# The negated row maxima of the second attention: where they are split into two bf16 parts, and when they are turned

**Trace summary.** How to read it: one execution, slowest core, us unless ns; L and a number is a source line. 1 busy time by engine, 2 the same in 40 slices (tenths; PEclk the granted TensorE clock), 3 DMA queues, 4 the chain that set the end, 5 groups by cost and what they waited for, 6 DMA issues and landing times.

```text
span 216.2 us, 3792 instructions; the slowest of 8 cores (211.5 to 216.2 us)
## 1 busy us (share of the span) xinstructions
PE 191.0 (88%) x1436; PEld 142.7 (66%) x1436; DVE 146.2 (68%) x355; ACT 109.7 (51%) x223; POOL 29.1 (13%) x31
## 2 busy tenths in 40 slices
PE   0298999999999999999988997989999999999960
PEld 0276888787796979878977985744544444755740
DVE  0505756887866677686778575899787897462373
ACT  2409956456425452352401534657768676585432
POOL 8100292000000660000000030570000000000000
PEclk9999999999999999999999999999999999999997
DMA  2992089200020399106000015022100000000002
GB/s 53 314 250 112 0 216 309 87 3 2 9 91 0 70 122 127 73 3 235 8 5 0 0 46 103 0 63 58 30 1 5 2 2 4 1 0 3 0 0 97
DMA packets 9057, 13.51 MB, mean 62 GB/s; under 512 B 1232, under 2 KB 6032, under 8 KB 9040
## 3 DMA queue, kind: packets, MB, share of 16 engines
q1 hardware_dynamic: 8480, 12.88, 24.0%
q0 software_dynamic: 128, 0.26, 0.4%
q10 hardware_dynamic: 432, 0.13, 0.3%
HBM read 9.57 MB, written 0.52 MB: 47 GB/s over the span
## 4 chain that ended last, share of the span: by engine, by line
PE 61%; DVE 26%; DMA 5%; ACT 3%; issue 3%; DVEq 0%; SPq 0%; ACTq 0%
PE ps_PJ L329 20%; DVE rowmax L1059 13%; PE ps_OA L615 5%; PE ps_S L329 4%; PE ps_S L408 4%; PE ps_T L329 4%; DMA arena<-in_w_vg 3%; PE ps_OA L442 3%; PE ps_OB L442 3%; DVE state L931 3%; PE ps_OB L421 2%; DMA arena<-arena 2%; PE ps_T L414 2%; PE ps_OB L439 2%; DVE arena L920 2%
## 5 line engine op out<-in xcount | busy, mean ns | idle before, releaser
L1059 DVE TENSOR_REDUCE rowmax<-ps_S 128x1 f32<-128x512 f32 x43 | 28.1, 682 | 5.1 <-PE ps_S L581 3.9
L865 ACT ACTIVATE arena<-ps_T 128x512 f32<-128x512 f32 x33 | 18.7, 604 | 3.6 <-PE ps_T L604 3.5
L581 PE MATMUL ps_S<-keys_area,arena 96*128 96x512 bf16 x43 | 16.1, 382 | 0.9 <-DMA arena<-arena 0.4
L736 ACT ACTIVATE arena<-ps_PJ 128x512 f32<-128x512 f32 x16 | 9.7, 606 | 13.2 <-PE ps_PJ L329 13.2
L604 PE MATMUL ps_T<-arena,keys_area 98*128 98x256 bf16 x86 | 15.8, 273 | 0.3 <-ACT arena L865 0.3
L1059 DVE TENSOR_REDUCE rowmax<-ps_PJ 128x1 f32<-128x512 f32 x21 | 14.3, 682 | 2.1 <-PE ps_PJ L581 1.6
L329 PE MATMUL ps_PJ<-ta_hi,wqk_hi 128*128 128x512 f32 x32 | 14.1, 439 | 0.9 <-DVE wqk_lo L915 0.9
L920 DVE SCALAR_TENSOR_TENSOR arena<-arena 128x512 f32<-128x512 f32 x16 | 11.1, 692 | 4.3 <-ACT arena L737 4.1
L615 PE MATMUL ps_OA<-arena,v 128*32 128x256 f32 x176 | 12.9, 386 | 0.0
L329 PE MATMUL ps_PJ<-ta_hi,wqk_lo 128*128 128x512 f32 x32 | 12.6, 394 | 0.0
L329 PE MATMUL ps_PJ<-ta_lo,wqk_hi 128*128 128x512 f32 x32 | 12.6, 392 | 0.0
(11 more groups left out here) (252 smaller groups left out, 518.4 us busy)
## 6 DMA issues: line engine op xcount, KB each, us to landing
keys_area<-arena SPq DMA_DIRECT2D x12, 128.0 KB, 5.7
arena<-arena SPq DMA_DIRECT2D x22, 64.0 KB, 2.7
keys_area<-in_w_vg SPq DMA_DIRECT2D x2, 512.0 KB, 8.4
keys_area<-in_w_qk SPq DMA_DIRECT2D x2, 512.0 KB, 10.0
arena<-in_w_out SPq DMA_DIRECT2D x2, 512.0 KB, 5.8
arena<-in_dft SPq DMA_DIRECT2D x1, 768.0 KB, 5.6
arena<-in_x_turned SPq DMA_DIRECT2D x2, 256.0 KB, 6.4
arena<-in_w_vg SPq DMA_DIRECT2D x2, 256.0 KB, 7.1
```

The source lines that it names most:

```text
L581: pe.matmul(ps[bank][:], qs[0:STACK, h, t * P:(t + 1) * P], ks[0:STACK, h, :], start=True, stop=True).then_inc(full_dve[bank], 1)
L736: act.activation(e_part[:, side, :], ps[PJ[side]][:], ACT.Exp)
L865: act.activation(probs[n % 3][:, 2 * jj:2 * jj + 2, :], ps[bank][:].rearrange("p (h t) -> p h t", h=2), ACT.Exp).then_inc(evacuated[bank], 1)
L1059: dve.tensor_reduce(dst, ps[bank][:], X, ALU.max).then_inc(evacuated[bank], 1)
```

**Old kernel.**

| | before |
|---|---|
| time, median of 3 (lowest, highest) | 218.33 us (217.31, 218.56) |
| span of the profiled execution, slowest core | 216.2 us |
| spans of the 8 cores | 211.5 to 216.2 us |
| busy TensorE, VectorE, ScalarE, GpSimd | 191.0, 146.2, 109.7, 29.1 us |
| granted TensorE clock, mean of dies 0 and 1 | 0.996, 0.994 |
| TensorE, VectorE busy in 140 to 150 us | 9.24, 9.51 of 10 us |
| TensorE, VectorE busy in 160 to 170 us | 9.74, 8.62 of 10 us |

**Computes.**

```python
# per core: x, ctx (512, 256), fp32
x = layernorm(x + gated_linear_attention(x))          # 16 heads of 64
q, k, v = heads(x @ W_q + b_q), heads(ctx @ W_k + b_k), heads(ctx @ W_v + b_v)   # 16 heads of 16
score = einsum('hqd,hkd->hqk', q, k) / sqrt(16)
attn = softmax(score, axis=-1)                        # subtracts each query's maximum over 512 keys
x = layernorm(x + merge(attn @ v) @ W_o + b_o)
x = layernorm(x + real(ifft(fft(x) @ w)) + bias)
```

**Change tried.** GpSimd, and not ScalarE and VectorE, makes the two bf16 parts, out of the maxima and before they are turned. TensorE turns both in one go (8 columns a tile, a bf16 product with a bf16 identity), and ScalarE copies all 8 rows, negated, in one instruction; VectorE's instruction L1064 is gone. For group 0 the turn stands behind unit 10 where it stood behind unit 9; for group g from 1 on it stands at the end of step 4g-4, behind the weighings of that step, where it stood before them. GpSimd splits group 0 behind its addition of the output bias to `xw` (L311) and ahead of `mix_lo` (L315), the others behind both. The sync and gpsimd blocks are moved behind the tensor block, for the semaphore counts, which moves no instruction.

```diff
-        mrow = sb("mrow", [4, 2, 2, HALF], BF16)
+        row_parts = sb("row_parts", [P, NG, 2, 2, 4], BF16)
+        ident_half = sb("ident_half", [P, P], BF16)
+        mrow = sb("mrow", [8, 2, HALF], BF16)
-        MAXIMA_AFTER = {8 * grp + 9: grp for grp in range(NG)}
-        SECOND_AFTER = {8: 0, **{8 * grp + 10: grp for grp in range(1, NG)}}
+        FIRST_MAXIMA_AFTER = 10
+        MAXIMA_STEPS = {4 * grp - 4: grp for grp in range(1, NG)}
# tensor
             def max_rows(grp):
-                bank, use = unit_use[8 * grp + 7]
-                pe.wait_ge(evacuated[bank], use)
+                pe.wait_ge(rows_parted, grp + 1)
                 claim(OB)
+                maxima_use[grp] = uses[OB]
                 for i in range(2):
-                    last = pe.transpose(ps[OB][0:4, i * P:(i + 1) * P], rowmax[:, grp, i, :], ident)
+                    last = pe.matmul(ps[OB][0:8, i * P:(i + 1) * P], row_parts[:, grp, i].rearrange("p s h -> p (s h)"),
+                                     ident_half[:], start=True, stop=True, skip_group_check=True)
                 last.then_inc(full_act[OB], 1)
...
             for i in range(AHEAD):
-                query_unit(i)
+                scores_by_query(i)
+                if i == FIRST_MAXIMA_AFTER:
+                    max_rows(0)
...
                     weigh(n - 2)
                     weigh(n - 1)
+                if n in MAXIMA_STEPS:
+                    max_rows(MAXIMA_STEPS[n])
# sync
             def stack_maxima(grp):
                 u, g = divmod(grp, 4)
-                for part, ready in enumerate((mrow_first, mrow_ready)):
+                sp.wait_ge(evacuated[OB], maxima_use[grp])
+                for part in range(2):
                     row = STACK + part
-                    sp.wait_ge(ready, grp + 1)
-                    sp.dma_start(qs[row:row + 1, 4 * g:4 * g + 4, u * HALF:(u + 1) * HALF], mrow[:, grp % 2, part, :]
-                                 ).then_inc(mrow_landed[grp % 2], 16)
+                    sp.dma_start(qs[row:row + 1, 4 * g:4 * g + 4, u * HALF:(u + 1) * HALF],
+                                 mrow[4 * part:4 * part + 4, grp % 2, :]).then_inc(mrow_landed[grp % 2], 16)
# gpsimd
+            pool.wait_ge(ident_landed, 16)
+            pool.tensor_copy(ident_half[:], ident).then_inc(filled, 1)
...
             pool.tensor_tensor(xw[:], xw[:], bo_rows[:].unsqueeze(1).to_broadcast([P, NT, C]), ALU.add
                                ).then_inc(biased, 1)
             pool.wait_ge(biased, 1)
+            def part_maxima(grp):
+                bank, use = unit_use[8 * grp + 7]
+                pool.wait_ge(evacuated[bank], use)
+                after(pool.tensor_copy(row_parts[:, grp, :, 0, :], rowmax[:, grp]))
+                pool.tensor_tensor(row_parts[:, grp, :, 1, :], rowmax[:, grp], row_parts[:, grp, :, 0, :], ALU.subtract
+                                   ).then_inc(rows_parted, 1)
+                pool.wait_ge(rows_parted, grp + 1)
+            part_maxima(0)
             pool.wait_ge(mix_hi_done, 1)
             pool.tensor_tensor(mix_lo[:].rearrange("p k c -> p (k c)"), mix_whole,
                                mix_hi[:].rearrange("p k c -> p (k c)").bitcast(F32), ALU.subtract).then_inc(mix_lo_done, 1)
+            for grp in range(1, NG):
+                part_maxima(grp)
# scalar
-                    act.activation(mrow[:, grp % 2, 0, :], ps[OB][0:4, 0:HALF], ACT.Copy, scale=-1.0
-                                   ).then_inc(mrow_first, 1)
+                act.activation(mrow[:, grp % 2, :], ps[OB][0:8, 0:HALF], ACT.Copy, scale=-1.0).then_inc(evacuated[OB], 1)
...
                 if kt == 0 and grp > 0:
                     keep_sums(grp - 1)
+                if n in MAXIMA_STEPS:
+                    max_rows(MAXIMA_STEPS[n])
# vector
-                if i in SECOND_AFTER:
-                    grp = SECOND_AFTER[i]
-                    seen["mrow"] += 1
-                    dve.wait_ge(mrow_first, seen["mrow"])
-                    after(dve.scalar_tensor_tensor(mrow[:, grp % 2, 1, :], ps[OB][0:4, 0:HALF], -1.0,
-                                                   mrow[:, grp % 2, 0, :], ALU.mult, ALU.subtract))
-                    dve.sem_inc(evacuated[OB], 1)
-                    dve.sem_inc(mrow_ready, 1)
```

More of the change, by code:

```diff
@@ L141, in decoder_kernel @@
         normed_by_act = sem("normed_by_act")
-        mrow_first = sem("mrow_first")
-        mrow_ready = sem("mrow_ready")
+        rows_parted = sem("rows_parted")
         mrow_landed = [sem(f"mrow_landed_{n}") for n in range(2)]
@@ L213, in decoder_kernel @@
         block = stack.enter_context(nc.Block())
[L214 to L257, removed]
-                for part, ready in enumerate((mrow_first, mrow_ready)):
-                    row = STACK + part
-                    sp.wait_ge(ready, grp + 1)
-                    sp.dma_start(qs[row:row + 1, 4 * g:4 * g + 4, u * HALF:(u + 1) * HALF], mrow[:, grp % 2, part, :]
-                                 ).then_inc(mrow_landed[grp % 2], 16)
[L263 to L316, removed]
@@ L317, in _ @@
+        unit_use, maxima_use = {}, {}
         @block.tensor
@@ L569, in _ @@
             spectrum(1, 1, 0)
-            unit_use = {}
             def scores_by_query(i):
@@ L649, in _ @@
             pe.wait_ge(rows_landed, 32)
-            pe.wait_ge(filled, 7)
+            pe.wait_ge(filled, 8)
             for i in range(AHEAD):
-                query_unit(i)
+                scores_by_query(i)
+                if i == FIRST_MAXIMA_AFTER:
+                    max_rows(0)
                 if i == 0:
@@ L671, in _ @@
                     scores_by_key(n, jj)
-                    query_unit(AHEAD + 2 * n + jj)
+                    if AHEAD + 2 * n + jj < UNITS:
+                        scores_by_query(AHEAD + 2 * n + jj)
                 if n == len(STEPS) - 1:
@@ L714, in _, with load, wait_split, stack_term @@
             mix(1)
+        @block.sync
+        def _(sp):
+            def load(n):
+                sp.dma_start(pieces[n][2], pieces[n][3]).then_inc(raw_landed[n], 16)
+            def wait_split(n):
+                sp.wait_ge(w_hi_done, n + 1)
+                sp.wait_ge(w_lo_done, n + 1)
+            for n in range(XT0, VG2):
+                load(n)
+            sp.dma_start(ident_mask[:], consts).then_inc(ident_landed, 16)
+            wait_split(VG1)
+            for n in (VG2, VG3, QK2, QK3):
+                load(n)
+            wait_split(QK1)
+            sp.dma_start(land[:], x).then_inc(x_landed, 16)
+            def stack_term(n, parts, part, dst, landed):
+                sp.dma_start(dst[n * HD:(n + 1) * HD], parts[:, part]
+                             ).then_inc(landed, 16)
+            sp.wait_ge(k_part_ready, 2)
+            load(OUT0)
+            wait_split(OUT0)
+            load(OUT1)
+            wait_split(QK3)
+            for m in range(2):
+                for n, (part, _query_part) in enumerate(TERMS):
+                    stack_term(n, parts_k[m], part, ks[:, 8 * m:8 * m + 8], keys_stacked[m])
+            wait_split(OUT1)
+            load(QO)
+            wait_split(QO)
+            for m in range(2):
+                sp.wait_ge(keys_stacked[m], ALL_TERMS)
+            sp.dma_start(w_spec, w_spec_in).then_inc(four_landed, 16)
+            sp.dma_start(table, dft).then_inc(four_landed, 16)
+            def stack_queries(u, m):
+                ts = slice(u * HALF, (u + 1) * HALF)
+                sp.wait_ge(q_first_ready, 2 * u + m + 1)
+                for n, (_key_part, part) in enumerate(TERMS):
+                    if u == m == 0 and part == 1:
+                        continue
+                    if part > 0:
+                        sp.wait_ge(q_part_ready[u][m], 1)
+                    stack_term(n, parts_q[m][:, :, ts], part, qs[:, 8 * m:8 * m + 8, ts], queries_stacked[u][m])
+            def stack_maxima(grp):
+                u, g = divmod(grp, 4)
+                sp.wait_ge(evacuated[OB], maxima_use[grp])
+                for part in range(2):
+                    row = STACK + part
+                    sp.dma_start(qs[row:row + 1, 4 * g:4 * g + 4, u * HALF:(u + 1) * HALF],
+                                 mrow[4 * part:4 * part + 4, grp % 2, :]).then_inc(mrow_landed[grp % 2], 16)
+            for m in range(2):
+                stack_queries(0, m)
+            for m in range(2):
+                stack_maxima(m)
+                stack_queries(1, m)
+            for grp in range(2, NG):
+                stack_maxima(grp)
+            for u in range(2):
+                sp.wait_ge(normed_by_act, 4 + u)
+                if u == 1:
+                    sp.wait_ge(out_ready, 1)
+                sp.dma_start(out[:, 2 * u:2 * u + 2, :], xw[:, 2 * u:2 * u + 2, :]
+                             ).then_inc(stored, 16)
+            sp.wait_ge(stored, 32)
@@ new lines, in _, with after @@
+        @block.gpsimd
+        def _(pool):
+            own = [0]
+            def after(ins):
```

(67 more changed lines are left out.)

**Outcome.** Run time went up by 1.2%.

| | before | after |
|---|---|---|
| time, median of 20 runs each (lowest, highest) | 216.96 us (215.33, 218.56) | 219.86 us (217.66, 221.56) |
| ratio of the undisturbed runs | | 1.0124, 95% interval 1.0098 to 1.0149 |
| span of the profiled execution, slowest core | 216.2 us | 217.7 us |
| busy TensorE, VectorE, ScalarE, GpSimd | 191.0, 146.2, 109.7, 29.1 us | 191.7, 144.0, 109.6, 32.5 us |
| granted clock, mean of dies 0 and 1 | 0.996, 0.994 | 0.989, 0.977 |

The kernel became slower by 1.2%. A ratio is taken from runs in which no die was disturbed and which lie within 1.5% of the fastest run of their kernel.

The account below looks back on a forecast made before the run. TensorE was taken to set the pace in the second attention, with VectorE's maxima causing most of its idle time. 218.3 us plus 3.5 lost at group 0 minus 4.1 gained gave 217.7, stated as 217.5 us, range 215.4 to 219.5.

Parts of the forecast that it names:

- The gain of the later groups: Second attention, groups after group 0: 0.65 us back for each of six, 0.2 us for the seventh, 4.1 us in all.
- its three terms: Each later group: 0.6 us back at the turn, about 0.2 us from VectorE's dropped remainder, about 0.15 us lost behind the weighings.
- The place and length of the wait: Group 0, split behind GpSimd's bias addition: parts there at about 143.9 us, TensorE standing from about 140.6 us.
- From the turn to step 0: Rest of mix matrix and units 11 to 15: about 2.9 us at VectorE's pace; step 0 comes 3.5 us later.
- The sum 218.3 + 3.5 - 4.1: Whole kernel: time before, plus step 0's delay, minus the later groups' gain, giving 217.7 us; 217.5 us was predicted.
- I expect no wait there: Later groups' turns behind the weighings: GpSimd has 1.3 us of weighings to split in, so no wait.
- The way to the slower side: Group 0's rows late, step 0 4.5 us late, groups giving only 2.5 us: 220.3 us; slower by over 0.5% given 0.24.

**Why the prediction missed.**

The forecast was 217.5 us, 0.8 us under a kernel before that was put at 218.3 us, with 215.4 to 219.5 us as the range; the measured time is 219.86 us beside 216.96 us before, a slowdown of 1.2%. **The main cause is TensorE's clock.** The change made TensorE stand 3.8 us for GpSimd's split of group 0, and behind that wait its granted clock fell from 1.00 (2.4 GHz) to 0.50 (1.2 GHz). With the same wait filled with 18 useless products the clock stayed at 1.00, step 0 (the first score product of the softmax) still came 4.0 us late, and the kernel took 217.71 us beside 217.75 us before, a ratio of 0.9987 (0.9954 to 1.0020).

Point by point:

- **The gain of the later groups.** Forecast were 0.65 us a group and 4.1 us in all. Measured are 0.72 us a group (6.79 us to 6.07 us) and 0.4 to 0.5 us in the last two; from step 0 to the last score product of the softmax the kernel with the wait filled needs 49.4 us where the kernel before needed 53.2, so 3.7 us. This held, and so did its three terms. The last query product and the turn took 0.90 us up to the weighings, now 0.31 (0.6 forecast, 0.59 measured). The short wait ahead of that product went from 0.44 to 0.22 us from start to start (0.2 forecast, 0.22 measured). The turn behind the weighings costs 0.08 us (0.15 forecast). With the turns put back ahead of the weighings the short wait stayed gone, but TensorE waited 0.67 us for GpSimd's split, and the period was 6.79 us again: without the new place of the turn nothing of the gain is left. That VectorE's instruction for the remainder was what caused the short wait was not tested alone.
- **The place and length of the wait.** The bias addition on GpSimd ends 10.7 us behind the first query product, and the turn behind it was forecast about 11.1 us behind that product. It was measured at 11.2 us on every core. This held. TensorE began to wait a little earlier than forecast, so the wait was 3.8 us and not 3.3.
- **From the turn to step 0.** Forecast were 2.9 us at VectorE's pace and so 3.5 us of loss in all. At full clock it is 3.2 us, the last 0.36 us of it a wait for the DMA of the rows, which makes 4.0 us of loss. With the half clock it is 3.2 to 4.1 us, and 4.0 to 4.8 us of loss. The first 0.5 us of the miss is here.
- **The step that failed: the loss was taken as the wait's length and what follows it at full speed.** The sum 218.3 + 3.5 - 4.1 has no term for the clock. With the terms as measured at full clock the change costs 4.0 - 3.7 = +0.3 us; in the kernel with the wait filled the last score product comes at 63.9 us behind the first query product, beside 63.6 us before, and the time is the same within the interval. The measured change was +2.9 us, so the missing term is about 2.6 us. It is small on most cores: the last score product comes 0.1 to 1.2 us later on six cores of the profile than with the wait filled. On the other two, at half clock for about 10 us, it comes 3.1 and 4.4 us later. The time is that of the slowest core: over 20 runs 34 of 160 core runs had such a low clock (mean over the span 0.963 to 0.973, 0.981 or more in all others), 217.9 us beside 215.0 us for the others in the median, and 18 of 20 runs had at least one. A loss that one core run in five has is paid in nearly every run.
- **"I expect no wait there", for the turns behind the weighings.** It holds for groups 2 to 7: a group is split in 0.47 us under weighings that last 0.9 us, not the 1.3 us that were forecast. The turn of group 1 stands in step 0, which has no weighings, and waited up to 0.75 us. In the changed kernel that did not matter measurably: with this turn a step later the ratio was 1.0097 (1.0054 to 1.0140) beside 1.0124 (1.0098 to 1.0149), and a core still ran 10 us at half clock.
- **The way to the slower side.** The way to a slower kernel was step 0 4.5 us late and a gain of only 2.5 us in the groups, together 220.3 us. That is near the measured 219.86 us by luck. Its later start lies within the measured 4.0 to 4.8 us, but the gain in the groups was 3.7 us, and it too has no term for the clock.

The wait alone, put into the kernel before, cost 6.1 us (223.88 us, ratio 1.0283), more than its 4.4 us. With only the split of group 0 moved ahead of GpSimd's long addition the change takes 216.72 us in the median of ten runs, beside 217.75 us, and group 1's turn then waits 1.45 us. With group 1's turn a step later as well it takes 213.05 us, beside 217.46 us, a ratio of 0.9806 (0.9770 to 0.9842). So the idea was worth 4 us, and the place of a 0.4 us split in GpSimd's queue, behind an addition of 2.3 us that can come after it, turned it into a loss.

The Trainium skill, "TensorE: Matmul & The Clock Gate", section "What's actually happening", says that the gate has just two rates, 1.2 and 2.4 GHz, and goes by how busy the engine has lately been. The windows of the changed kernel agree: whole stretches read 0.50 or 1.00, and on every core the first low one begins between 0.2 us before and 1.3 us behind the end of the wait of 3.8 us. The same page of the Trainium skill, section "Wait — 56ns, not 53.3ns?", puts 512 columns at 426.7 ns from start to start when cold and 215.7 ns when warm. The changed kernel shows it on core 4: 0.43 us from the query product at 144.44 to the next start at half clock, 0.22 us from the one at 155.12.

```profile
144.44 0.63 PE L479 MATMUL ps_S<-keys_area,arena 96*128 96x512 bf16 x1
144.87 0.42 PE L498 MATMUL ps_T<-arena,keys_area 98*128 98x256 bf16 x1
...
155.12 0.38 PE L479 MATMUL ps_PJ<-keys_area,arena 96*128 96x512 bf16 x1
155.34 0.38 PE L498 MATMUL ps_PJ<-arena,keys_area 98*128 98x256 bf16 x2
```

**What to carry to other kernels.**

When a change makes a busy TensorE stand for some microseconds, price the clock behind the wait and not only the wait, and price it on the worst core, since the slowest core is what is timed; filling the wait with useless products is a cheap test of that term. A helper engine with 15% of busy time is not free at a given moment: look what its queue holds in front of the new work at the first use, and whether the first round of a loop has the cover that the later rounds have. Work that waits for the latest result of another engine belongs behind work that does not.

**What the runs showed of the hardware that was not expected.**

- The half clock lasts differently on cores that run the same program with the same wait (3.8 us): 3.4 us on six cores, 10.2 us on one, and on one 3.4 and again 6.8 us. Behind a wait of 4.4 us in the kernel before it was 3.4 us on three cores and 6.8 us on five. In 10 of the 10.2 us the first core's TensorE counted as busy without a gap (10.00 of 10 us), with 47 matmul instructions instead of 78. What decides it was not found.
- Behind a wait of 1.44 us three of eight cores fell to half clock in one kernel and one of eight in another; behind a wait of 0.45 us (group 0 split early and the turn of group 1 a step later) and one of 0.62 us (the long wait filled with products) none of the eight cores of a profile did.
- GpSimd needs 0.19 and 0.21 us for operations on 128x8 elements, with 0.08 us between them, and 0.67 us for one on 128x256: small pieces of work go well there, if they come in time.
